# Two convolution taps as extra matmuls, and a gap of two steps between two feed-forwards

### What is the reference?

```python
x = x + ffn(layernorm(x))
x = x + ssm(layernorm(x))
x = x + ffn(layernorm(x))

def ssm(x):                                   # x: 1024 x 256 a sequence
    xc = depthwise_conv(x, conv_w) + conv_b   # 4 taps, one row behind, two ahead
    proj = xc @ Win + b_in                    # 16 + 32 + 32 columns
    delta, B_in, C = proj[:, :16], pair_mean(proj[:, 16:48]), pair_mean(proj[:, 48:])
    dA = softplus(delta) * A
    A_bar = exp(dA)
    h = scan(A_bar, B_bar_scale(A_bar, dA) * B_in)   # h[t] = A_bar[t] h[t-1] + B_bar[t]
    return (C * h) @ Wout + b_out
```

### Which lines change?

It makes scaled copies of the projection's weights, one for the third and one for the fourth tap, once on VectorE. The projection of a half then has six matmuls of 512 columns where it had two: the sum of taps one and two times the old weights, and the normalized rows, shifted by two and by three, times the scaled copies. All six are added up in the same bank. Four of them stand at the end of one step, the two for the fourth tap behind the transposes of the next. VectorE keeps two folds of six for a half. The layer's stages from the logarithms on, and the first tap and the projection's beginning, come one step earlier, and GAP goes from 3 to 2, so the second feed-forward's tiles enter one step earlier.

```diff
-    GAP = 3
+    GAP = 2
...
-    PROJECT_STEP = START
-    TAP_STEP = [step - 1 for step in PROJECT_STEP]
-    LOG_STEP = [step + 1 for step in PROJECT_STEP]
+    FIRST_TAP_STEP = [step - 2 for step in START]
+    NEAR_STEP = [step - 1 for step in START]
+    FAR_STEP = START
+    LOG_STEP = FAR_STEP
     SOFT_STEP = [step + 1 for step in LOG_STEP]
     SCAN_STEP = [step + 1 for step in SOFT_STEP]
...
+    w_far = sb("w_far", [P, 2, DC, rows])
...
             if live(h):
                 wait_some(pe, hT_ready, 2 * through(h - 1))
                 transpose_h(h, 0, HT_FIRST)
+            state_space_far(k)
             if live(x):
...
-            state_space_project(k)
+            state_space_near(k)
             state_space_pair(k + 1)
...
-        def state_space_project(k):
-            if k in PROJECT_STEP:
-                u = PROJECT_STEP.index(k)
+        def shifted(u, c, tap):
+
+            s, first = u // 2, u % 2 * HALF + tap
+            return s_normT[:, s, c, first:first + HALF]
+
+        def state_space_near(k):
+            if k in NEAR_STEP:
+                u = NEAR_STEP.index(k)
                 if u == 0:
                     pe.wait_ge(s_w_ready, 1)
+                    pe.wait_ge(s_far_ready, FAR_WEIGHTS)
 
                     pe.wait_ge(before.y_ready, before.groups)
-                pe.wait_ge(conv_step, FOLDS * (u + 1))
+                pe.wait_ge(conv_step, DC * (u + 1))
+                pe.wait_ge(s_normT_ready, last_tile[u] + 1)
 
                 wait_some(pe, gated_ready, u)
                 for c in range(DC):
-                    last = nc.tensor.matmul(s_ps, ssm.w_mean[:, c], s_conv[:, u % 2, c],
-                                            start=c == 0, stop=c == DC - 1)
+                    nc.tensor.matmul(s_ps, ssm.w_mean[:, c], s_conv[:, u % 2, c], start=c == 0, stop=False)
+                for c in range(DC):
+                    nc.tensor.matmul(s_ps, w_far[:, 0, c], shifted(u, c, 2), start=False, stop=False)
+
+        def state_space_far(k):
+            if k in FAR_STEP:
+                u = FAR_STEP.index(k)
+                for c in range(DC):
+                    last = nc.tensor.matmul(s_ps, w_far[:, 1, c], shifted(u, c, 3), start=False, stop=c == DC - 1)
                 last.then_inc(projected, 1)
...
         def first_tap(k):
-            if k in TAP_STEP:
-                u = TAP_STEP.index(k)
+            if k in FIRST_TAP_STEP:
+                u = FIRST_TAP_STEP.index(k)
                 s, h, cols = u // 2, u % 2, half_cols(u)
-                act.wait_ge(s_normT_ready, last_tile[u] + 1)
+                act.wait_ge(s_normT_ready, (u + 1) * per_half)
...
+            for tap in (2, 3):
+                for c in range(DC):
+                    nc.vector.tensor_scalar(w_far[:, tap - 2, c], ssm.w_mean[:, c], ssm.tap[:, c, tap:tap + 1], None,
+                                            ALU.mult).then_inc(s_far_ready, 1)
...
-            fold_taps(k)
+            second_tap(k)
...
-        def fold_taps(k):
-            if k in PROJECT_STEP:
-                u = PROJECT_STEP.index(k)
+        def second_tap(k):
+            if k in NEAR_STEP:
+                u = NEAR_STEP.index(k)
                 s, h, cols = u // 2, u % 2, half_cols(u)
                 dve.wait_ge(tap_ready, DC * (u + 1))
-                for tap in range(1, TAPS):
-                    for c in range(DC):
-                        wait_some(dve, conv_step, FOLDS * u + (tap - 2) * DC + c + 1)
-                        sums = s_conv[:, h, c, 0:cols]
-                        nc.vector.scalar_tensor_tensor(sums, s_normT[:, s, c, h * HALF + tap:h * HALF + tap + cols],
-                                                       ssm.tap[:, c, tap:tap + 1], sums, ALU.mult, ALU.add).then_inc(conv_step, 1)
+                for c in range(DC):
+                    sums = s_conv[:, h, c, 0:cols]
+                    nc.vector.scalar_tensor_tensor(sums, s_normT[:, s, c, h * HALF + 1:h * HALF + 1 + cols],
+                                                   ssm.tap[:, c, 1:2], sums, ALU.mult, ALU.add).then_inc(conv_step, 1)
```

More of the change, by code:

```diff
@@ L1045, in feed_forwards_and_state_space @@
         sem("s_bias_step"))
+    s_far_ready = sem("s_far_ready")
     s_bn_ready, s_stats, s_eps_ready, s_rstd_ready, s_shift_ready, s_norm_ready = (
@@ L1058, in feed_forwards_and_state_space @@
     W_STEPS, A_STEPS, BIAS_STEPS = 5, 11, 3
-    FOLDS = (TAPS - 1) * DC
+    FAR_WEIGHTS = 2 * DC
     SCAN_STEPS = 4
```

### Where does the old version spend its time?

The page is one execution under the profiler, slowest core; times in us unless marked ns, Lnnn a source line. Parts: engine busy times, 40 slices in busy tenths (PEclk is TensorE's granted clock), DMA queues, the critical chain, the costliest instruction groups (busy, mean ns, idle before and its releaser), DMA issues. The chain is left out here.

```text
span 459.8 us, 8760 instructions; the slowest of 8 cores (454.3 to 459.8 us)
## 1 busy us (share of the span) xinstructions
PE 362.7 (79%) x3089; PEld 235.2 (51%) x3089; DVE 366.3 (80%) x715; ACT 277.7 (60%) x602; POOL 199.8 (43%) x282
## 2 busy tenths in 40 slices
PE   0919878796667679999878896795597799999965
PEld 0515554545564346666555554453255566666643
DVE  1396879898868888999988988854898799999861
ACT  2232254534468768888797559747759767775631
POOL 2250434526144666776584335342135334563220
PEclk9967799999756989999998898677989999999996
DMA  7930000000000000000000000000000000000000
GB/s 180 233 80 2 0 3 1 3 2 1 2 0 0 2 1 1 1 2 0 2 1 1 0 2 0 2 0 0 2 0 19 7 23 3 25 23 24 24 24 24
DMA packets 9614, 8.31 MB, mean 18 GB/s; under 512 B 1873, under 2 KB 9314, under 8 KB 9570
## 3 DMA queue, kind: packets, MB, share of 16 engines
q1 hardware_dynamic: 9570, 7.74, 6.4%
HBM read 5.64 MB, written 2.10 MB: 17 GB/s over the span
## 5 line engine op out<-in xcount | busy, mean ns | idle before, releaser
L1204 PE MATMUL banks<-gateT,f_xT 128*128 128x192 f16 (+1 forms) x384 | 75.8, 349 | 30.2 <-ACT f_xT L1305 30.2
L1142 POOL TENSOR_TENSOR f_t<-f_t,f_inverse 128x960 f32<-128x960 f32 (+2 forms) x38 | 60.7, 1597 | 87.0 <-DVE f_inverse L1564 86.8
L1204 PEld LDWEIGHTS banks<-gateT,f_xT 128*128 128x128 f16 x384 | 36.7, 107 | 61.1 <-ACT f_xT L1305 35.8
L1204 PE MATMUL banks<-upT,f_xT 128*128 128x512 f16 (+1 forms) x384 | 67.8, 316 | 0.0
L1534 DVE SCALAR_TENSOR_TENSOR f_total<-f_magic,f_t 128x960 f32<-128x960 f32 (+2 forms) x38 | 39.3, 1034 | 25.5 <-ACT f_magic L1315 25.4
L1204 PEld LDWEIGHTS banks<-upT,f_xT 128*128 128x128 f16 x384 | 33.9, 100 | 17.0
L1507 DVE TENSOR_REDUCE f_scale<-f_t 128x60 f32<-128x960 f32 (+2 forms) x38 | 37.6, 990 | 4.4 <-ACT f_t L1346 1.5
L1549 DVE SCALAR_TENSOR_TENSOR f_on_grid<-f_magic,f_total 128x960 f16<-128x960 f32 (+2 forms) x38 | 37.9, 999 | 0.6
L1305 ACT ACTIVATE f_xT<-banks 128x512 f16<-128x512 f16 x32 | 18.9, 589 | 27.1 <-PE banks L1198 27.1
L1315 ACT ACTIVATE f_magic<-f_t 128x960 f32<-128x960 f32 (+2 forms) x38 | 33.2, 873 | 3.0 <-POOL f_t L1142 2.7
L1499 DVE SCALAR_TENSOR_TENSOR f_t<-banks,units,f_silu 128x704 f32<-128x704 f32 x32 | 28.1, 879 | 8.3 <-ACT f_silu L1334 8.2
(11 more groups left out here) (191 smaller groups left out, 866.5 us busy)
## 6 DMA issues: line engine op xcount, KB each, us to landing
x_res<-L_attn_a_x SPq DMA_DIRECT2D x4, 512.0 KB, 8.8
out<-x_res SPq DMA_DIRECT2D x8, 256.0 KB, 2.1
w_rows<-L_ffn_w_down SPq DMA_DIRECT2D x1, 704.0 KB, 12.1
w_rows<-L_ffn_w_gate SPq DMA_DIRECT2D x1, 640.0 KB, 7.9
w_rows<-L_ffn_w_up SPq DMA_DIRECT2D x1, 640.0 KB, 10.7
w_qkg<-L_attn_a_Wq SPq DMA_DIRECT2D x1, 128.0 KB, 3.8
w_qkg<-L_attn_a_Wk SPq DMA_DIRECT2D x1, 128.0 KB, 3.7
w_qkg<-L_attn_a_Wg SPq DMA_DIRECT2D x1, 128.0 KB, 3.9
```

What stands on the lines that cost most here:

```text
L1142: nc.gpsimd.tensor_tensor(t, t, broadcast(inverse[:, blocks].unsqueeze(2), [P, count, QBLOCK]), ALU.mult).then_inc(t_ready, 1)
L1204: last = nc.tensor.matmul(out[:, first:end], xT[:, n % 2, c], w[:, side, wc, first:end], start=j == 0, stop=j == len(passes) - 1)
```

### What were the times without the change?

| | |
|---|---|
| time, median of 3 runs | 461.65 us (461.31 to 464.96) |
| the profiled execution: time, span of its slowest core (core 6) | 461.64 us, 459.8 us |
| spans of the 8 cores | 454.3 to 459.8 us |
| TensorE busy (matmul) | 362.7 us, 79% |
| VectorE busy | 366.3 us, 80% |
| ScalarE busy | 277.7 us, 60% |
| GpSimd busy | 199.8 us, 43% |
| mean granted TensorE clock, core 6 | 0.894 |

### What was predicted before the run?

The prediction took no engine as full between the feed-forwards, each step being a round of waits between engines. From 461.65 us it took 5.4 for the gap and 1.2 for the taps: 455.0 us, between 448.5 and 462.5 us.

### Did it help?

New time over old: 1.0239, so slower.

The changed kernel is slower: 473.6 us median (473.54 to 475.24, 4 runs) against 462.75 us for the kernel before, run beside it. The ratio is 1.0239 (95% interval 1.0186 to 1.0291). The profiled execution took 473.54 us, with a span of 471.7 us on its slowest core (core 0). Now and then an execution runs slower, at a lower granted clock on several cores; the ratios and intervals in this document leave such executions out.

A forecast was written before the change was run, and what follows sets the result against it.

The forecast's parts named there:

- The shorter gap gives 5.4 us: Between the feed-forwards, two partial steps (8.46 and 8.16 us) become one full step with a scan (11.23 us), gaining 5.4 us.
- VectorE was the longer engine in the four steps with folds: In four steps such as step 20, moving taps to TensorE, which spreads its part over two steps each, gains 1.2 us.
- The lost folds free 11.9 us of VectorE: Ahead of the rounding that feeds TensorE, VectorE loses 16 of its 24 folds of 745 ns, 11.9 us in all.
- 16 matmuls cost 19 us: On TensorE, the 16 added projection matmuls cost 1.19 us each, 19 us before any hiding.
- The pairs of the fourth tap: Four matmul pairs stand where TensorE waits for f_xT anyway, 0.94 us a step, which hides 3.8 us.
- The other side: TensorE sets the full steps, lost folds give nothing, 15 us of matmuls add in full: 471 us; slower given 0.12.

### Why was the prediction wrong?

**The cause.** The 16 added matmuls, 15 us of TensorE, stand in steps where TensorE has almost no room. Leaving them out, with all else as changed, takes the kernel from 473.6 to 466.0 us (ratios to the kernel before of 1.0239 and 1.0056), 7.6 of the 10.9 us that it had become slower. The folds that VectorE lost in exchange gave nothing back, and the shorter gap, which was to gain 5.4 us, gained nothing either. Some 2.6 us stay with the 16 matmuls gone; their cause is open.

**Point by point.**

- *The shorter gap gives 5.4 us* (two partial steps of 8.46 and 8.16 us against one full step with a scan, 11.23 us). Wrong in size: it gave nothing that can be measured. With only the gap put back to three the kernel took 474.4 us against 473.6, and with gap and stages changed but all folds on VectorE 463.5 us against 463.2 before. I priced the merged step alone, and it was even shorter than I said (8.60 us). But the hole in the pipeline passes on to the later stages and makes steps with state-space work shorter there: in the changed kernel four steps near the end take 42.7 us with a gap of two and 38.1 us with a gap of three. With gap and stages changed and the folds kept, the granted clock also fell to 0.86 in the first half's step with the decays on 7 of 8 cores; that step took 12.4 us there, 10.7 us on the core that kept 1.00, and 10.4 to 10.5 us before.
- *VectorE was the longer engine in the four steps with folds, TensorE can spread its part over two steps each, 1.2 us gained.* This is the step that failed most. VectorE was the longer engine (10.67 of 10.80 us busy in the first of them), but TensorE had little left: it was busy for 9.13 us of that step and for 7.00 of the 7.10 us of the next. With the new matmuls it is busy for 10.90 of 10.90 us and sets the step. The measured exchange is a loss: with the taps moved to TensorE and nothing else changed the kernel took 479.8 us, a ratio of 1.0335.
- *The lost folds free 11.9 us of VectorE.* The durations of folds overlap a little (six take 4.06 us together), so the folds take 10.5 us less (16.2 to 5.7); VectorE's whole busy time fell by 8.3 us, and none of it is seen at the end: with gap and stages as changed, 16 folds fewer and no matmuls in their place gave 466.0 us against 463.5 with all folds. The folds had put off VectorE's rounding, and TensorE did the projection's two old matmuls (1.94 us) meanwhile; without the folds the rounding is done sooner, and the projection holds up the transposes behind it, so one wait replaces the other.
- *16 matmuls cost 19 us.* Too much: I multiplied durations that overlap. Four records of 592 ns take 1.88 us together, so the 16 matmuls are 15 us, as the busy time shows (362.7 to 377.6). The Trainium skill ("Perfetto Trace Analysis", section Identifying the Most-Contended Engine) says that matmul busy time is not a good measure of how near TensorE is to its limit, since matmuls are pipelined. In this trace the sum of the durations was the bad measure (19 us for 15), while the busy time of the single step (10.90 of 10.90 us) told rightly which engine sets it.
- *The pairs of the fourth tap, put behind the transposes, are hidden in TensorE's wait for f_xT (the entering tile, transposed), 3.8 us.* Wrong: I took the mean wait of all steps, 0.94 us. In the step that takes the first of these pairs the wait is 0.24 us long when the pair is left out, since TensorE comes late there and f_xT is almost done; so the pair of 1.90 us starts the gate's matmuls 1.4 us behind f_xT. Leaving out all pairs of the fourth tap gave 4.7 us, but a part of that is the clock's: the granted clock fell to 0.88 in the next step of the changed kernel and stayed at 1.00 without these pairs, which is worth 1.7 us there. Since it fell again, on 7 of 8 cores, with the third tap left out as well, the fall can't be put down to these pairs.
- *The other side: TensorE sets the full steps, the lost folds give nothing, 461.65 - 5.4 + 15 = 471 us.* This mechanism is what happened; that its number lies near the 473.6 us is luck, since the gap did not give the 5.4 us and the matmuls cost 7.6 us and not 15. I gave "slower" 0.12, though the trace of before had the condition: in plain full steps TensorE is busy for 6.9 of 7.0 us, VectorE for 6.4.

Open stays why the clock falls in that step: TensorE is idle for the same 2.2 us ahead of it whether the clock then falls or not.

### What carries over to other kernels?

Before moving work from a full engine to another, read the receiver's busy time in the very steps, and in the next ones, not the share of the span: here TensorE had 1.7 us free in the step with the folds and 0.1 us in the next for 3.8 us of matmuls. Ask also what the work that goes away was covering. And a gap in a software pipeline can be a shelter for what else runs in it, in every stage that it passes: here the step that was saved came back where the sheltered work met fuller steps.

### What did the runs show of the hardware?

The same instructions took 12.50 or 10.80 us in one step of one execution, depending on the clock granted to the core. In the kernel with the matmuls of the third and fourth tap left out, step 13 on core 3 and on core 4:

```profile
230.50:243.00 12.50, 9.21 (x67) 5.91 (x64) 9.63 (x13) 9.88 (x19) 7.14 (x9) 0.86 0.00 1
```

```profile
227.50:238.30 10.80, 7.52 (x67) 5.13 (x64) 7.92 (x13) 9.84 (x19) 7.21 (x9) 1.00 0.00 1
```

The first six gate matmuls of that step took 2.65 us on core 3 and, on core 4, 1.47 us, both behind an idle time of 2.21 us. That is a factor of 1.8, near that of the 1.2 GHz level to the 2.4 GHz one: core 3's granted clock was 0.53 over these 2.65 us. Seven of the eight cores ran this step at 0.86, and core 4 alone at 1.00. The Trainium skill ("TensorE: Matmul & The Clock Gate", Part 1: The HAM clock gate) knows these two levels, granted by how busy TensorE has been; the durations agree with the levels, and no run here tells why core 4 got the higher one and the others the lower.
